# 32-column products in layer 0, and masks in PSUM with one head's T on GpSimd in layer 1, in a two-layer graph attention kernel

## The edit

In layer 0 each value product of 64 columns becomes two of 32 columns, on strips of their own. In its last pass several small steps take other slots: the LayerNorm steps 9 to 15 of the pair before the last go to the first tile of layer 1, and its transposes to layer 1's tile 4. In layer 1, from tile 12 on, ScalarE writes the mask twice, to one of two PSUM banks (5 and 7) for VectorE and to SBUF for GpSimd, one tile ahead where it was two; VectorE makes `T` for heads 0 to 6 with the mask read from PSUM, and GpSimd makes head 7 in two instructions. The transposes of finished sums use PSUM bank 6 alone, where they took turns with bank 7. The diff, cut to its core:

```diff
--- before
+++ after
@@ -70,6 +70,8 @@
     HZ = 2 * H + 1
     LAST, OLD_V = 3, 5
+    POOL_FROM = 12
+    MASK_BANK = (5, 7)
     LN0 = 4
@@ -276,6 +279,14 @@
 
             return num * NQ + Q + 1
+
+        def by_pool(num):
+
+            return (H - 1,) if num >= POOL_FROM else ()
+
+        def pool_made(num):
+
+            return sum(len(by_pool(m)) for m in range(num + 1))
 
@@ -349,6 +360,7 @@
                     S, _, end = segs[g - 2]
                     sp.wait_ge(t_made, (S * NT + end) * NQ)
+                    sp.wait_ge(p_made, pool_made(S * NT + end - 1))
                     load_rows(g, segs[g][0])
@@ -363,6 +375,29 @@
                                     pattern=[[-1, P]], channel_multiplier=1).then_inc(ident, 1)
 
+            def program(kvals):
+                segs = segments(kvals)
+                pool.wait_ge(tab_exp, 2)
+                pool.wait_ge(t0_made, NP * NT)
+                pool.wait_ge(t0_used, NP * NJ)
+                for g, (S, j0, j1) in enumerate(segs):
+                    if g == 1:
+                        pool.wait_ge(tab_exp, 6)
+                    for jt in range(j0, j1):
+                        num = S * NT + jt
+                        if num == FOURTH:
+                            pool.wait_ge(tab_in, 5)
+                        for h in by_pool(num):
+                            own = T[place(num)][:, h, :]
+                            pool.wait_ge(r_ready, g * H + h + 1)
+                            if used_by(num) >= 0:
+                                pool.wait_ge(pe_quad, used_by(num) * NQ + h // 4 + 1)
+                            nc.gpsimd.tensor_scalar(own, R[g % 2][:, h, :], 1.0, th[:, jt, S * H + h:S * H + h + 1],
+                                                    ALU.min, ALU.max).then_inc(p_max, 1)
+                            pool.wait_ge(mask_sb, num - POOL_FROM + 1)
+                            pool.wait_ge(p_max, pool_made(num))
+                            nc.gpsimd.tensor_tensor(own, own, M[:, num % US, :], ALU.mult).then_inc(p_made, 1)
+            both_paths(pool, program)
         CONSTS = 7 + CL
@@ -585,11 +620,11 @@
                     if p == 0 and g == 3:
                         weights_s()
-                    if p > 1 and g == 2:
+                    if p > 1 and g == (2, 1)[p - 2]:
                         t_out(2 * (p - 2))
                     if p == 3 and g == 2:
                         t_out(3)
-                    if p == NP - 1 and g == 3:
+                    if p == NP - 1 and g == 4:
                         pair_square(p - 1)
@@ -644,9 +679,24 @@
                     if num >= 2:
                         act.wait_ge(mask_made, num - 1)
+                    if num >= POOL_FROM + 2:
+                        act.wait_ge(mask_sb, num - 1 - POOL_FROM)
                     nc.scalar.activation(Mt[:, u, :], code[:, jt, :], ACT.Abs, bias=classneg[:, S:S + 1])\
                         .then_inc(abs_done, 1)
                     act.wait_ge(abs_done, num + 1)
+                    if num >= POOL_FROM:
+                        if num >= POOL_FROM + 2:
+                            act.wait_ge(t_made, (num - 1) * NQ)
+                        else:
+                            act.wait_ge(t_sb, NI)
+                        nc.scalar.activation(ps[:, MASK_BANK[num % 2], :], Mt[:, u, :], ACT.Relu, bias=onesF[:, 0:1],
+                                             scale=-1.0).then_inc(mask_made, 1)
+                        act.wait_ge(t_made, (num - US + 1) * NQ)
+                        if num >= POOL_FROM + US:
+                            act.wait_ge(p_made, pool_made(num - US))
+                        nc.scalar.activation(M[:, m, :], Mt[:, u, :], ACT.Relu, bias=onesF[:, 0:1], scale=-1.0)\
+                            .then_inc(mask_sb, 1)
+                        return
                     if num >= US:
@@ -720,9 +770,10 @@
                         pair_elu(NP - 1)
                     if jt == 5:
+                        pair_hT(NP - 2)
                         pair_square_summed(NP - 1)
-                    if jt in (5, 6, 10, 11):
-                        t_out({5: 4, 6: 5, 10: 6, 11: 7}[jt])
+                    if jt in (6, 7, 10, 11):
+                        t_out({6: 4, 7: 5, 10: 6, 11: 7}[jt])
                     if jt == 7:
@@ -745,7 +796,6 @@
                 stage(0, 0, range(4, H))
                 mask(0, 2)
-                pair_hT(NP - 2)
                 for g, (S, j0, j1) in enumerate(segs):
@@ -754,12 +804,13 @@
                         if S > 0 or jt > 0:
                             stage(S, jt)
-                            if jt + 2 < NT:
-                                mask(S, jt + 2)
-                            elif S + 1 < n:
-                                mask(S + 1, jt + 2 - NT)
+                            num = S * NT + jt
+                            if num + 2 < POOL_FROM:
+                                mask(0, jt + 2)
                         if g == 0:
                             wrap_up(jt)
+                        if POOL_FROM <= S * NT + jt + 1 < n * NT:
+                            mask((S * NT + jt + 1) // NT, (jt + 1) % NT)
                         if g > 0 and at == 0:
@@ -963,9 +1014,8 @@
             LN_AT = {24: (0,), 25: (1,), 28: (2,), 29: (3, 4, 5, 6, 7, 8), 30: (9, 10, 11, 12, 13, 14), 31: (15,)}
             FINISH_AT_LAST = {11: (0, 1), 12: (2, 3), 13: (4,), 14: (5,)}
-            ELU_AT_LAST = {15: 0, 18: 1}
-            LN_AT_LAST = {19: (0,), 20: (1,), 22: (2,), 23: (3,), 24: (4,), 25: (5, 6), 26: (7,), 27: (8, 9), 28: (10,),
-                          29: (11, 12), 30: (13,), 31: (14, 15)}
+            ELU_AT_LAST = {15: 0, 20: 1}
+            LN_AT_LAST = {21: (0,), 22: (1,), 25: (2,), 26: (3,), 27: (4,), 28: (5,), 29: (6,), 30: (7,), 31: (8,)}
             for p in range(NP):
@@ -1043,21 +1093,29 @@
                     dve.wait_ge(mask_made, num + 1)
                     for h in heads:
+                        if h in by_pool(num):
+                            small_steps(g, jt - j0, h)
+                            continue
                         if jt == j0:
                             dve.wait_ge(r_ready, g * H + h + 1)
                         if h % 4 == 0 and last_use >= 0:
                             dve.wait_ge(pe_quad, last_use * NQ + h // 4 + 1)
                         p = nc.vector.scalar_tensor_tensor(
                             out=T[u][:, h, :], in0=R[g % 2][:, h, :], scalar=th[:, jt, S * H + h:S * H + h + 1],
-                            in1=M[:, num % US, :], op0=ALU.max, op1=ALU.min)
-                        if h % 4 == 3:
+                            in1=M[:, num % US, :] if num < POOL_FROM else ps[:, MASK_BANK[num % 2], :],
+                            op0=ALU.max, op1=ALU.min)
+                        if h == max(m for m in range(h // 4 * 4, h // 4 * 4 + 4) if m not in by_pool(num)):
                             p.then_inc(t_made, 1)
-                        if g == 0:
-                            wrap_up(jt * H + h)
-                        elif (jt - j0) * H + h in SCALES_AT:
-                            scale_step(g - 1, SCALES_AT[(jt - j0) * H + h])
-                        elif g > 1 and (jt - j0) * H + h in ADDS_AT:
-                            add_sums(g - 1, ADDS_AT[(jt - j0) * H + h])
+                        small_steps(g, jt - j0, h)
+
+                def small_steps(g, at, h):
+
+                    if g == 0:
+                        wrap_up(at * H + h)
+                    elif at * H + h in SCALES_AT:
+                        scale_step(g - 1, SCALES_AT[at * H + h])
+                    elif g > 1 and at * H + h in ADDS_AT:
+                        add_sums(g - 1, ADDS_AT[at * H + h])
 
@@ -1123,6 +1181,8 @@
                     if p in (32, 40):
                         elu_step(NP - 1, 0 if p == 32 else 1)
+                    if 1 <= p <= LN_LAST - 8:
+                        pair_ln(NP - 2, p + 8)
                     if LN_AT <= p < LN_AT + 2:
@@ -1395,9 +1455,11 @@
                     for e in range(TG):
                         for half in range(2):
-                            last = nc.tensor.matmul(ps[F * half:F * half + F, bank, :], W0e[:, jq * TG + e, :],
-                                                    moving(e, half), start=first and e == 0,
-                                                    stop=last_jq and e == TG - 1)
+                            for f0 in (0, 32):
+                                r = F * half + f0
+                                last = nc.tensor.matmul(ps[r:r + 32, bank, :], W0e[:, jq * TG + e, f0:f0 + 32],
+                                                        moving(e, half), start=first and e == 0,
+                                                        stop=last_jq and e == TG - 1, tile_position=(0, r))
                     return last
@@ -1535,7 +1597,7 @@
                     if p == 0 and jq == 14:
                         wh_mean()
-                    if p > 0 and jq == NJ - 1:
```

(34 more changed lines are left out.)

## The computation

```python
def layer0(x, adj, W, a):              # h = relu(layernorm(x))
    Wh = h @ W                         # 4096 x 64
    e = (Wh @ a[:64, 0])[:, None] + (Wh @ a[64:, 0])[None, :]
    e = where(e > 0, e, 0.2 * e)
    att = softmax(where(adj > 0, e, -9e15), axis=1)
    return x + elu(att @ Wh)

def layer1(x, edges, Q, K, V, a, Pw, Pb):   # h = relu(layernorm(x))
    S1 = einsum('id,kdh->ikh', h @ Qw + Qb, a[:, :512, :])
    S2 = einsum('jd,kdh->jkh', h @ Kw + Kb, a[:, 512:, :])
    kidx = clip(edges, 0, 7)
    e = leaky_relu(S1[i, kidx] + S2[j, kidx], 0.2)        # one for each head
    attn = softmax(where(edges >= 0, e, 0), axis=1)
    out = einsum('ijh,jhd->ihd', attn, V.reshape(n, 8, 64))
    return x + out.reshape(n, 512) @ Pw + Pb
```

## Baseline

| what | value |
| --- | --- |
| time, median of 3 runs | 605.76 us (605.51 to 630.93) |
| the profiled execution's own time | 605.44 us |
| its span, slowest core | 603.4 us (cores 601.5 to 603.4) |
| granted TensorE clock, mean of each core | 0.989 to 0.994 |
| PE busy | 572.0 us, 95% |
| DVE busy | 568.7 us, 94% |
| ACT busy | 433.6 us, 72% |
| POOL busy | 0.7 us |
| DMA | 76.39 MB, nearly all of it ahead of 230 us |
| layer 0's last product, layer 1's first | about 235 us |

### Profiler output for the unedited kernel

How to read it: one execution, slowest core, us unless ns; L and a number is a source line. 1 busy time by engine, 2 the same in 40 slices (tenths; PEclk the granted TensorE clock), 3 DMA queues, 4 the chain that set the end, 5 groups by cost and what they waited for, 6 DMA issues and landing times.

```text
span 603.4 us, 11589 instructions; the slowest of 8 cores (601.5 to 603.4 us)
## 1 busy us (share of the span) xinstructions
PE 572.0 (95%) x4537; PEld 186.8 (31%) x4537; DVE 568.7 (94%) x872; ACT 433.6 (72%) x969; POOL 0.7 (0%) x6
## 2 busy tenths in 40 slices
PE   3599999999999899989999799999999999999997
PEld 2424423223223222222322233333222233232224
DVE  6799787999999989999999999999999999999987
ACT  3879879977877668665859864973976669676703
POOL 0000000000000000000000000000000000000000
PEclk9789999999999999999999999999999999999999
DMA  8999999999999934000002100000000000000000
GB/s 235 297 332 337 336 335 340 341 326 341 334 330 341 339 162 154 2 1 2 1 2 86 56 2 1 1 1 2 1 1 2 2 1 2 1 1 2 2 2 12
DMA packets 11293, 76.39 MB, mean 127 GB/s; under 512 B 2073, under 2 KB 2073, under 8 KB 2658
## 3 DMA queue, kind: packets, MB, share of 16 engines
q1 hardware_dynamic: 11234, 75.59, 37.6%
HBM read 75.31 MB, written 0.28 MB: 125 GB/s over the span
## 4 chain that ended last, share of the span: by engine, by line
PE 68%; DVE 11%; DMA 10%; ACT 6%; issue 4%; DVEq 0%; ACTq 0%
PE ps L1599 31%; PE ps L1611 16%; PE ps L1398 10%; DMA raw<-in_adj 9%; PE ps L1407 5%; DVE T L1050 4%; ACT pos L381 2%; DVE T0s L1050 2%; DVE T L911 2%; PE ps L1649 1%; ACT bt L474 1%; DMA x_h<-in_x 1%; PE ps L1278 1%; DVE x_h L1050 1%; PE ps L1268 1%
## 5 line engine op out<-in xcount | busy, mean ns | idle before, releaser
L1050 DVE SCALAR_TENSOR_TENSOR T<-R,th,M 128x512 f32<-128x512 f32 x272 | 183.0, 740 | 0.0
L911 DVE SCALAR_TENSOR_TENSOR T<-r,th,pos 128x1024 f32<-128x1024 f32 x128 | 158.6, 1277 | 11.4 <-PE ps L1407 5.2
L381 ACT ACTIVATE pos<-raw 128x2048 bf16<-128x2048 int32 x64 | 120.8, 1906 | 27.1 <-DMA raw<-in_adj 26.9
L662 ACT ACTIVATE Ws<-h,bt 128x64 f32<-128x64 f32 x512 | 128.6, 337 | 1.5 <-PE ps L1611 1.4
L1398 PE MATMUL ps<-T,wh 128*64 128x512 f32 x512 | 121.0, 608 | 5.3 <-DVE T L911 5.3
L1599 PE MATMUL ps<-T,Ws 128*32 128x512 f32 x1088 | 123.1, 593 | 0.8 <-DVE T L1050 0.7
L1050 DVE SCALAR_TENSOR_TENSOR T0s<-R,th,M 128x512 f32<-128x512 f32 x136 | 93.7, 740 | 0.5 <-ACT R L638 0.4
L652 ACT ACTIVATE M<-Mt,onesF 128x512 bf16<-128x512 bf16 x64 | 46.2, 722 | 53.6 <-DVE T L1050 22.2
L1050 DVE SCALAR_TENSOR_TENSOR x_h<-R,th,M 128x512 f32<-128x512 f32 x104 | 70.0, 740 | 0.3 <-ACT M L652 0.3
L1407 PE MATMUL ps<-T,d0e 128*32 128x512 f32 x512 | 64.3, 607 | 0.0
L1611 PE MATMUL ps<-T,dz 128*2 128x512 f32 x544 | 63.3, 592 | 1.0 <-ACT Ws L662 1.0
(11 more groups left out here) (228 smaller groups left out, 333.3 us busy)
## 6 DMA issues: line engine op xcount, KB each, us to landing
raw<-in_adj SPq DMA_DIRECT2D x64, 1024.0 KB, 19.4
R<-row_scores SPq DMA_DIRECT2D x3, 2048.0 KB, 9.2
x_h<-in_x SPq DMA_DIRECT2D x2, 512.0 KB, 6.2
A0s<-in_qkv SPq DMA_DIRECT2D x1, 390.0 KB
bt<-in_a SPq DMA_DIRECT2D x1, 256.0 KB
row_scores<-A0s SPq DMA_DIRECT2D x1, 144.0 KB
bt<-in_Pw SPq DMA_DIRECT2D x1, 128.0 KB
out<-res SPq DMA_DIRECT2D x1, 128.0 KB, 2.4
```

The lines of the kernel that those rows point to most:

```text
L381: nc.scalar.activation(pos[:, u // 2 % PN, :, u % 2 * CH:(u % 2 + 1) * CH], raw[:, u % RS, :, :], ACT.Relu)\
L662: w = nc.scalar.activation(Ws[:, u, h, :], h0[:, jt, :], ACT.Copy, scale=dd[:, jt, S * H + h:S * H + h + 1])
L911: nc.vector.scalar_tensor_tensor(out=T0[:, num % TS, :], in0=r0[:, p % 2, :], scalar=th0[:, jt:jt + 1], in1=pos[:, (p * NG1 + jt // UJ) % ...
L1050: p = nc.vector.scalar_tensor_tensor(out=T[u][:, h, :], in0=R[g % 2][:, h, :], scalar=th[:, jt, S * H + h:S * H + h + 1], in1=M[:, num % U ...
```

## Measured

The kernel now needs 0.93% less time.

| | us (median) | ratio to before, 95% interval |
| --- | --- | --- |
| before | 605.6 | |
| after | 600.0 (599.28 to 600.57, 4 runs) | 0.9907 [0.9895, 0.992] |

What follows compares the result with a forecast made beforehand. Prediction: TensorE and VectorE both close to full in layer 0, VectorE the limit from 300 to 340 us, then TensorE; 4 us from layer 0 plus 2.5 from layer 1 makes 6.5, so 605.8 to 599 us, range 592.5 to 607.

Steps and rivals of the forecast that it cites:

- TensorE sets the pace of layer 1 from 340 us on: Layer 1 from about 340 us: TensorE is the limit, busy all 60 us from 400 to 460 us, 0.107 us a record.
- Layer 0 gives 4 us through shorter TensorE pairs: Layer 0: 32-column products save 0.135 us a pair, 3.8 us over 28 pairs; 4 us counted with the slots moved.
- the 3.8 us forecast for the time behind 150 us: Layer 0 after about 150 us, no longer hidden by the adjacency's DMA: 28 pairs save 0.135 us each.
- Layer 1 gives 2.5 us by freeing VectorE: Layer 1 from tile 12: VectorE's seven heads take 4.7 us for 5.4, leaving the path; TensorE wins 1 to 3 us.
- The second mask fits into ScalarE: Layer 1: ScalarE, busy 42.44 of 60 us, has room for a second mask of 0.72 us a tile.
- the two terms: Layer 0's 4 us and layer 1's 2.5 us, summed to a saving of 6.5 us.
- The way to the other side: Layer 1: VectorE's head rises to 0.80 us through GpSimd's traffic or PSUM, ending about 622 us; slower by over 2%: 0.06.
- Its second condition: For the slow outcome of about 622 us in layer 1, the late mask must stall VectorE as well.

## Afterwards

### Why the prediction was right on the time, and what was wrong in it

**The main cause.** The changed kernel leaves layer 0 earlier, and layer 1, which runs at TensorE's pace, neither adds to what is left of that lead nor uses it up, as long as no wait takes TensorE's clock. With layer 0's part alone the typical core's span goes from 602.35 to 598.0 us; with layer 1's part alone it stays at 602.65; with both it is 596.7. On the slowest core, which sets the time, the parts need each other: 603.5 us before, 600.55 with layer 0's part, 604.2 with layer 1's, 598.05 with both. In time layer 0's part alone gives 1.5 of the 5.6 us (604.1 us); what the other 4.1 are made of is shown only in part, as said below.

**TensorE sets the pace of layer 1 from 340 us on: right.** 64 value records take 6.87 us before and after, and the same products stand at 521.59 and at 516.97 us. VectorE lost 8.6 us of work between 400 and 460 us, and TensorE's busy time didn't rise.

**Layer 0 gives 4 us through shorter TensorE pairs, the moved slots adding next to nothing: the size came out about right (4.35 us on the typical core), its parts did not.** A pair of tiles went from 2.72 to 2.575 us, 0.145 us where 0.135 was forecast. At the end of layer 0 the 32-column products alone put the typical core of the profiled execution 5.2 us ahead, and the moved slots alone, which the forecast left at some tenths, 3.7 us. In the trace of the latter a TensorE wait of 2.21 us for ScalarE, at a score product of the last pass, is gone. Why the shorter products gain more there than the 3.8 us forecast for the time behind 150 us stays open. With both, the last products of layer 0 begin 8.3 us earlier, and the handover, which the forecast doesn't have, takes some 2 us back: the first rows of layer 1 come only 2.6 us earlier than before, and TensorE waits up to 1.7 us for VectorE's first tile and 2.0 us for ScalarE's value blocks. Over all executions the spans show less of each: 2.55 us from the products alone (the kernel took 603.6 us), 2.75 from the slots alone (604.3), 4.35 from both.

**Layer 1 gives 2.5 us by freeing VectorE: this is the step that failed.** With layer 1's part alone the kernel took 606.2 us, not 603. Around the start of the second segment TensorE had waited 0.73, 0.83 and 1.61 us for VectorE; it now waits 1.67 us for ScalarE's evacuation of the sums and 0.89 us for VectorE, and passes this stretch 1.1 us faster. But it waits another 1.25 us at the start of the third segment, where it had not waited at all. There VectorE, with a head less to make, stands still for 6.7 us, since ScalarE writes the mask late, behind the evacuation of the sums and one tile ahead where it was two. The gain of 1.1 us and the loss of 1.25 cancel. "The second mask fits into ScalarE" was read from an average, busy 42.44 of 60 us. Leaving that mask out took about 1.1 us off the time, by ending the wait of 1.67 us; the waits at the third segment stayed, so they come not from the third instruction but from the rest of the new order.

In company the part does give more, 2.5 us in the slowest span and 4.1 us in time, yet not as forecast. With layer 0's part alone five of eight cores of the profiled execution lose an estimated 1.8 us to a clock of 0.92 behind the wait of 1.61 us, and with both parts no core does there. That these falls make up the whole 2.5 us isn't shown. That the forecast's size for this part matches the 2.5 us in the slowest span is luck.

**Adding the two terms was wrong even where the sum came out.** The forecast was 599 us and the kernel took 600.0, but alone the parts gave 1.5 us and nothing (606.2 for 605.6, within the interval); together 5.6. 1.5 us of the difference lies between the slowest span and the execution's time (3.5 us in the three kernels that have layer 0's moved slots and no work of GpSimd in layer 1, 2.0 in the five others, before and after among them), and no record shows it.

**The way to the other side did not come.** It asked for 0.80 us a head; VectorE took 0.67 us, with GpSimd at work beside it for 1.86 us a tile. Its second condition, a late mask that stalls VectorE, did come, at the start of the third segment, and cost TensorE 1.25 us. GpSimd's head is nonetheless what the scheme stands on: given back to VectorE, with the masks still in PSUM, the kernel took 605.7 us.

### What to carry to other kernels

Where one engine is full from some point on, price each part of a change by when it hands over to that point and by what the next stage needs first, and look at the engine that takes on the extra work tile by tile where segments change, not by its share of a window. Run the parts alone and together: two parts that remove each other's limits, or each other's waits, don't add up. A TensorE wait of 1.6 us cost some cores here about its own length again in clock (an estimated 1.8 us), so look at the clock behind each wait and not only at the sum of the waits. And where a wait has several conditions, see which engine had finished last: the profile named ScalarE for waits that VectorE ended.

### What the runs showed of the hardware

**The granted clock fell behind waits of 1.6 to 2 us, on some cores and not on others.** In the changed kernel TensorE waits 2.0 us before 233 us, and between 234 and 236 us the slowest core's clock is 0.55, which is near the lower of the two levels (1.2 GHz):

```profile
core 7: us, PE busy (x) PEld busy (x) DVE busy (x) ACT busy (x) POOL busy (x), PEclk, DMA share, GB/s
...
232.00:234.00 2.00, 0.97 (x12) 0.37 (x16) 2.00 (x4) 1.97 (x7) 0.00 (x0) 1.00 0.96 410
234.00:236.00 2.00, 2.00 (x15) 0.55 (x8) 2.00 (x4) 2.00 (x9) 0.00 (x0) 0.55 0.03 8
236.00:238.00 2.00, 2.00 (x11) 0.32 (x9) 2.00 (x4) 1.97 (x6) 0.00 (x0) 0.59 0.00 0
238.00:240.00 2.00, 2.00 (x24) 1.28 (x24) 2.00 (x4) 2.00 (x8) 0.00 (x0) 1.00 0.00 0
...
```

Of the eight cores of this execution only 4, 6 and 7 show it, and they are its three slowest (598.3, 597.0 and 598.6 us; the others 593.9 to 596.7). A fall doesn't make a core the slowest by itself: in the kernel without the mask in SBUF, cores 0 and 7 have it (0.91 from 226 to 244 us) with spans of 596.3 and 595.9 us, and the slowest, core 1 with 597.9, has none, but waits of 2.16 and 2.02 us there. The same waits left the clock whole on other cores, and what decides between them stays open. The Trainium skill, TensorE: Matmul & The Clock Gate, section Part 1, describes a gate that goes by the engine's recent activity and has two levels, 1.2 and 2.4 GHz; that the clock falls behind waits agrees, and readings such as 0.92 between the levels are means over a stretch that can hold both.

**Four 32-column products side by side ran at 0.107 us a record in both layers**, 64 records in 6.87 us, while 64-column products two by two, with 32-column sums between them, took 5.44 us for two pairs of tiles that the new form does in 5.15. The Trainium skill, TensorE: Matmul & The Clock Gate, section Part 3, tells that several small matmuls run at the same time on different tiles of the array; the trace agrees, a record lasting 592 ns, one ending each 107.

**Time outside the records**: 2.0 us in the median between the slowest span and the execution's time in five kernels, 3.5 us in three. Which part of the code decides it is open: GpSimd's work in layer 1 brings it back to 2.0 where layer 0's slots are moved, and where they are not, it is 2.0 with and without that work.
